# A ten-step graph propagation and an edge attention on one core: three turns of each step start on rows already stored, four last blocks come through a small matrix, dense items run five turns ahead

## What was changed

- **Lists.** `SUM_TILES` 140 to 284 and `SUM_CHUNKS` 2 to 3: chunk 2 (36 rounds of four tiles) is summed instead of folded and comes last. The list of repeats is split: 128 rows for groups 0 and 1, 128 rows for groups 2 to 5, so that each group has one spill item: 349 items and 594 units a step.
- **Lead.** `DENSE_ITERS` 80, and every item runs five turns earlier (`DENSE_LEAD`). The first 23 items of a step (39 units) run in turns 75 to 79 of the step before; those of step 0 run in its turn 0, which has 46 units. Group 5 is updated at turn 75 (store at 77), block 93 still at 76, block 94 at 78, 95 and 96 at 79, 97 at 80.
- **Early turns.** From step 1 on GpSimd waits at the start only for the stores of blocks below 94 (`LATE_FROM`) and of the groups, and for the four late blocks only before turn 3 (`EARLY`). In turns 0 to 2 an edge whose source lies in block 94 or above gathers row 0 with weight 0. Its part comes from four more products a turn, of the late block with a matrix of 128 x up to 174 that holds the weights. The twelve matrices are made in step 0, turns 2 to 15: VectorE writes one-hots, TensorE does six products 128 x 128 x 128, VectorE copies the result.
- **Order on ScalarE.** The planes of the next step's turn 0 are made ahead of the late stores.
- The gathers of the spill rows move from turn 1 to turn 3; an unused way to make planes on VectorE goes.

```diff
-SUM_TILES = 140
+SUM_TILES = 284
+SPILL_OF = (0, 0, 1, 1, 1, 1)
-DENSE_ITERS = 78
+DENSE_ITERS = 80
+DENSE_LEAD = 5
+EARLY = 3
+LATE_FROM = 94
-SUM_CHUNKS = 2
+SUM_CHUNKS = 3
...
-        GROUP_ITEMS[g] += [("spill", g, b) for b in range(SPILL)]
+        GROUP_ITEMS[g] += [("spill", g, SPILL_OF[g])]
...
-        ITEM_AT.append(done_work * DENSE_ITERS // ALL_WORK)
+        at = done_work * DENSE_ITERS // ALL_WORK
+        ITEM_AT.append(at - DENSE_LEAD - (1 if at < DENSE_LEAD else 0))
...
+    def items_in(k, i):
+        if k == 0 and i == 0:
+            return [(0, m) for m in range(LOADS_PER) if ITEM_AT[m] <= 0]
+        here = [(k, m) for m in range(LOADS_PER) if ITEM_AT[m] == i]
+        return here + [(k + 1, m) for m in range(LOADS_PER) if ITEM_AT[m] == i - LOOPS and k + 1 < STEPS]
...
             if k:
-                pool.wait_ge(node_stored, 16 * k * len(UPDATES))
+                pool.wait_ge(node_stored, 16 * k * EARLY_STORES)
+            if k == 1:
+                pool.wait_ge(early_made, 1)
             for i in range(ITERS):
                 n = k * ITERS + i
+                if k and i == EARLY:
+                    pool.wait_ge(late_stored, 16 * k * LATE_STORES)
...
-                if i == 1:
+                if i == EARLY:
...
+                    rows, idx = node_rows[k % 2], src_idx[:, t:t + 1]
+                    if k and i < EARLY:
+                        rows, idx = rows[0:LATE_FROM * P, :], early_idx[:, t - DENSE_TILES:t - DENSE_TILES + 1]
...
             for i in range(LOOPS):
-                expand(k, i)
+                if i or not k:
+                    expand(k, i)
                 if i in GROUP_AT:
                     copy_sum(k, GROUP_AT[i])
-                while k + 1 < STEPS and stored < len(UPDATES) and UPDATES[stored][1] <= (i if i >= DENSE_ITERS else i - 2):
+                if i == LOOPS - 1 and k + 1 < STEPS:
+                    expand(k + 1, 0)
+                while k + 1 < STEPS and stored < len(UPDATES) and UPDATES[stored][1] <= (i if i == LOOPS - 1 else i - 2):
...
+        def late_job(i):
+            n = i - 2
+            if n == 0:
+                early_tables()
+            if n >= 1:
+                dve.wait_ge(late_made, n)
+                a, j = divmod(n - 1, LATE_SRC)
+                to = late_half[j % 2][:, j // 2, a, 0:WIN[a][1]]
+                step(v.tensor_copy(to, banks[:, 3 + (i + 1) % 2, 2 * P:2 * P + WIN[a][1]]))
+            if n < LATE_JOBS:
+                a, j = divmod(n, LATE_SRC)
+                if j == 0:
+                    for s in range(TPI):
+                        t = DENSE_TILES + a * TPI + s
+                        v.tensor_scalar(late_dst[:, s, :], iota_ps, rel[:, t:t + 1], w_tab[:, t:t + 1], ALU.is_equal, ALU.mult)
+                v.tensor_tensor(late_src, iota_ps.unsqueeze(1).broadcast_to([P, TPI, P]), late_rel[:, j, a * TPI:(a + 1) * TPI].unsqueeze(2).broadcast_to([P, TPI, P]), ALU.is_equal).then_inc(late_hots, 1)
...
+        def late_product(i):
+            n = i - 3
+            pe.wait_ge(late_hots, n + 1)
+            if n == LATE_JOBS:
+                return
+            a = n // LATE_SRC
+            for s in range(TPI):
+                at = 2 * P + OFF[a][s // 2]
+                last = mm(banks[:, 3 + (i + 1) % 2, at:at + P], late_src[:, s, :], late_dst[:, s, :], start=s == 0, stop=s == TPI - 1, skip_group_check=True)
+            last.then_inc(late_made, 1)
...
+                if k == 0 and 3 <= i <= 3 + LATE_JOBS:
+                    late_product(i)
...
+                    if k and i < EARLY:
+                        node_ready(k, NB - 1)
+                        for j in range(LATE_SRC):
+                            h = j % 2
+                            last = mm(win[h * D:(h + 1) * D, 0:WIN[i][1]], by_block(k, LATE_FROM + j), late_half[j % 2][:, j // 2, i, 0:WIN[i][1]],
+                                      start=False, stop=j >= LATE_SRC - 2, tile_position=(0, h * D), skip_group_check=True)
```

More of the change, by code:

```diff
@@ L1204, in fast, with windows @@
     low_ni = nat_f[:, 0].bitcast(I32)
+    def windows(first_pair, n, per):
+        win, off = [], []
+        for i in range(n):
+            b = BASE[first_pair + i * per:first_pair + (i + 1) * per]
+            win.append((b[0], min(b[-1] + P, NT) - b[0]))
+            off.append([z - b[0] for z in b])
+            assert b[-1] + P - b[0] <= 256
+        return win, off
+    WIN, OFF = windows(DENSE_TILES // 2, ITERS, TPI // 2)
     carve = Carver()
@@ L1217, in fast @@
     u_of = [u_sb[:, :], u_other]
+    EARLY_TILES = EARLY * TPI
+    LATE_SRC = NB - LATE_FROM
+    LATE_W = max(n for first, n in WIN[:EARLY])
+    early_idx = carve(EARLY_TILES, dt=I32)
+    early_w = carve(EARLY_TILES)
+    early_src = carve(EARLY_TILES)
+    late_rel = carve(LATE_SRC, EARLY_TILES)
+    late_half = [carve(LATE_SRC // 2, EARLY, LATE_W), w_tab[:, 0:LATE_SRC // 2 * EARLY * LATE_W].rearrange("p (j a c) -> p j a c", j=LATE_SRC // 2, a=EARLY)]
+    late_dst = blank[:, 0:TPI * P].rearrange("p (s c) -> p s c", s=TPI)
+    late_src = u_other[:, (NB - TPI * P // D) * D:NB * D].rearrange("p (s c) -> p s c", s=TPI)
+    assert LATE_SRC % 2 == 0 and LATE_SRC // 2 * EARLY * LATE_W <= DENSE_TILES and LATE_W <= 2 * P and LATE_SRC >= 4
     steps_end = carve.at
@@ L1458, in fast @@
     assert len(UPDATED_AT) == NB
+    EARLY_STORES = sum(1 for kind, i, what in UPDATES if kind == "dense" or what[-1] < LATE_FROM)
+    LATE_STORES = len(UPDATES) - EARLY_STORES
+    assert all(kind == "dense" or what[0] >= LATE_FROM or what[-1] < LATE_FROM for kind, i, what in UPDATES)
     ROUNDS = DENSE_TILES // STREAMS
@@ L1723, in run_act, with expand @@
     def run_act(act):
-        def expand(k, i):
-            for m in ITEMS_IN[i]:
+        def expand(step, i):
+            for k, m in items_in(step, i):
                 if ITEMS[m][0] != "pair":
@@ L1733, in expand @@
                 for half in range(2):
-                    if not plane_by_dve(q, half):
-                        nc.scalar.activation(planes[:, q % PLANES, half, :], ring[:, n % SLOTS, :], ACT.Relu, scale=-1.0 if half else 1.0).then_inc(planes_act, 1)
+                    nc.scalar.activation(planes[:, q % PLANES, half, :], ring[:, n % SLOTS, :], ACT.Relu, scale=-1.0 if half else 1.0).then_inc(planes_act, 1)
         def copy_sum(k, g):
@@ L1748, in store @@
             j0, m = blocks[0], len(blocks)
-            act.dma_start(node_rows[(k + 1) % 2][j0 * P:(j0 + m) * P, :].rearrange("(j p) f -> p j f", p=P), by_node(u_of[(k + 1) % 2], j0, j0 + m)).then_inc(node_stored, 16)
+            act.dma_start(node_rows[(k + 1) % 2][j0 * P:(j0 + m) * P, :].rearrange("(j p) f -> p j f", p=P), by_node(u_of[(k + 1) % 2], j0, j0 + m)).then_inc(late_stored if blocks[0] >= LATE_FROM else node_stored, 16)
         for k in range(STEPS):
@@ L2144, in hot_windows @@
                 t = DENSE_TILES + i * TPI + s
-                last = v.tensor_scalar(hot[:, n % 2, s, :], iota_ps, rel[:, t:t + 1], w_tab[:, t:t + 1], ALU.is_equal, ALU.mult)
+                w = early_w[:, t - DENSE_TILES:t - DENSE_TILES + 1] if k and i < EARLY else w_tab[:, t:t + 1]
+                last = v.tensor_scalar(hot[:, n % 2, s, :], iota_ps, rel[:, t:t + 1], w, ALU.is_equal, ALU.mult)
             last.then_inc(hot_made, 1)
@@ L2443, in run_pe @@
                 n = k * ITERS + i
-                for m in ITEMS_IN[i]:
-                    item(k, m)
+                for of, m in items_in(k, i):
+                    item(of, m)
                 free = k * LOOPS + i - 1
```

101 lines of the change are left out of this document (48 added, 53 removed).

## The computation

```python
wn = w * inv_sqrt_out[s] * inv_sqrt_in[d]          # edges and one self loop per node
def step(h, _):                                    # ten times
    agg = segment_sum(h[s] * wn[:, None], d, num_segments=n)
    return 0.9 * agg + 0.1 * feat_0, None
x = layernorm(x + h)
# then, over the same edges, eight heads of eight features:
score = exp(clip(sum(Kh[src] * Qh[dst] * Eh / sqrt(8), -1), -5, 5))
x = layernorm(x + segment_sum(Vh[src] * score, dst))
```

## Where the time went without the edit

| | us |
|---|---|
| median of three runs | 9817.76 |
| the profiled execution | 9812.78 |
| its span, first to last instruction | 9811.0 |
| setup, to the first gather | 1544.1 |
| ten steps, first to last gather | 1544.1 to 7723.2 |
| attention, to the end | about 2080 |

### Its profile

How to read it: one execution, slowest core, us unless ns; L and a number is a source line. 1 busy time by engine, 2 the same in 40 slices (tenths; PEclk the granted TensorE clock), 3 DMA queues, 4 the chain that set the end, 5 groups by cost and what they waited for, 6 DMA issues and landing times.

```text
span 9811.0 us, 144509 instructions
## 1 busy us (share of the span) xinstructions
PE 8199.2 (84%) x50331; PEld 4388.2 (45%) x50331; DVE 4937.7 (50%) x14443; ACT 5555.9 (57%) x7289; POOL 7177.9 (73%) x7703
## 2 busy tenths in 40 slices
PE   4777506999999999999999999999999866666666
PEld 4767402333333333333333333333333465655665
DVE  9999702444444444444344443444434555566666
ACT  2444205777777777777777777777777611111111
POOL 6777777767777777677777777767777577777776
PEclk5555558999999999999999999999999777777676
DMA  9983516999999999999999999989999755555554
GB/s 374 370 312 111 133 0 240 347 312 345 347 309 349 312 343 346 311 349 317 339 348 308 347 322 333 347 309 348 336 317 343 225 151 147 144 145 143 146 144 119
DMA packets 1399247, 2670.74 MB, mean 272 GB/s; under 512 B 684538, under 2 KB 702877, under 8 KB 1398384
## 3 DMA queue, kind: packets, MB, share of 16 engines
q1 hardware_dynamic: 978576, 2245.87, 64.2%
q0 software_dynamic: 248000, 261.74, 11.1%
q10 hardware_dynamic: 171936, 153.78, 5.2%
HBM read 2428.16 MB, written 232.42 MB: 271 GB/s over the span
## 4 chain that ended last, share of the span: by engine, by line
PE 45%; POOL 30%; issue 12%; DVE 9%; DMA 3%; ACT 1%; SPq 0%; DVEq 0%; POOLq 0%; ACTq 0%
PE banks L2410 37%; POOL arena L1679 15%; POOL arena L1663 12%; PE banks L2461 4%; DVE arena L1964 4%; DVE arena L2031 3%; POOL dense L1639 2%; PE banks L2454 1%; POOL dense L1635 1%; DMA arena<-node_rows,src_idx 1%; PE banks L2378 1%; DMA arena<-dense 1%; PE banks L2492 0%; ACT arena L1714 0%; DMA arena<-in_edge_weight_dram 0%
## 5 line engine op out<-in xcount | busy, mean ns | idle before, releaser
L1663 POOL DMA_INDIRECT arena<-node_rows,src_idx x4800 | 4530.1, 944 | 1627.9 <-issue 1450.6
L1735 ACT ACTIVATE arena<-arena 128x1024 f32<-128x1024 f32 x4900 | 4761.6, 1044 | 1690.3 <-DMA arena<-dense 1535.0
L2410 PE MATMUL banks<-arena,u_sb 128*64 128x512 f32 x11760 | 2611.5, 595 | 399.5 <-ACT arena L1735 399.4
L2410 PE MATMUL banks<-arena 128*64 128x512 f32 x12240 | 2714.7, 594 | 19.5 <-ACT arena L1735 19.4
L1679 POOL DMA_INDIRECT arena<-kv_rows,src_idx x1568 | 1486.1, 948 | 548.3 <-issue 477.6
L2410 PEld LDWEIGHTS banks<-arena,u_sb 128*64 128x64 f32 x11760 | 841.3, 138 | 1872.0 <-issue 1784.5
L2145 DVE TENSOR_SCALAR arena<-banks,rel,w_tab 128x128 f32<-128x128 f32 x4800 | 1603.2, 403 | 122.8 <-DVE arena L2162 97.6
L2410 PEld LDWEIGHTS banks<-arena 128*64 128x64 f32 x12240 | 876.5, 137 | 1544.5 <-issue 1461.9
L1639 POOL DMA_INDIRECT dense<-arena x1012 | 984.9, 973 | 381.8 <-issue 323.0
L2378 PE MATMUL banks<-arena 128*128 128x98 f32 x3136 | 720.6, 423 | 354.2 <-ACT arena L1714 342.9
L1814 ACT ACTIVATE banks<-arena 128x64 f32<-128x64 f32 x196 | 44.6, 228 | 1678.0 <-DVEq L2288 1678.0
(11 more groups left out here) (247 smaller groups left out, 5763.4 us busy)
## 6 DMA issues: line engine op xcount, KB each, us to landing
arena<-dense SPq DMA_DIRECT2D x3550, 512.0 KB
dense<-blank SPq DMA_DIRECT2D x10, 13056.0 KB, 108.4
arena<-in_dst_dram SPq DMA_DIRECT2D x195, 512.0 KB
arena<-node_rows,src_idx POOLq DMA_INDIRECT x4800
dense<-blank SPq DMA_DIRECT2D x1, 51200.0 KB, 240.8
arena<-in_edge_attr_dram SPq DMA_DIRECT2D x195, 256.0 KB
x_sb<-key_rows ACTq DMA_DIRECT2D x27, 1792.0 KB, 13.4
u_sb<-key_rows ACTq DMA_DIRECT2D x22, 1792.0 KB
```

Source lines behind the costliest of these rows:

```text
L1663: gp.indirect_dma_start(out=rows_in[:, n % ROWS, s, :], out_offset=None, in_=node_rows[k % 2], in_offset=bass.IndirectOffsetOnAxis(ap=src_ ...
L1735: nc.scalar.activation(planes[:, q % PLANES, half, :], ring[:, n % SLOTS, :], ACT.Relu, scale=-1.0 if half else 1.0).then_inc(planes_act, 1)
L2410: done = mm(banks[h * D:(h + 1) * D, sum_slot(k, g), :], u, rows[:, h * 512:(h + 1) * 512], start=first, stop=last, tile_position=(0, h * ...
```

## Timing with the edit

The edit saved 0.91% of the run time.

The changed kernel takes **9724.83 us**, the median of 4 runs (9724.68 to 9737.83), against 9818.78 for the kernel before on the same chip: ratio 0.9909, 95% interval 0.9892 to 0.9926. It is 89 us faster; 117 were forecast, for 9701. Its profiled span is 9723.2 us against 9811.0, 87.8 less.

The account below looks back on a forecast made before the run. GpSimd's program plus its wait for stores was taken as the bound, TensorE nearly level. -143.6 + 23.5 - 6 + 8 = -118 us, -117 with rounding, gave 9701 us; own range 9683 to 9735, overall 9662 to 9765.

Parts of the forecast that it names:

- What bounds: Steps before the change: GpSimd's own program of 602 us plus its store wait is the period, about 619.5 us.
- Part 1: Steps, lead of five turns and spill items: TensorE needs 598 us, GpSimd 602, so the steps become GpSimd's.
- The rival of TensorE as the bound: Steps: each turn costs TensorE 1% more than summed, its step 604 to 610 us; 9720 to 9775; chance 10%.
- Part 2: Step boundaries, early start: the eight later store waits go, 143.6 us; late stores stay hidden before turn 3.
- Part 3: Step 0, with 46 units in turn 0 and the twelve matrices: step 1 starts later, a loss of 23.5 us.
- Part 4: Kernel end: group 5's update no longer lies between the last window and the last block, 6 us less.
- Part 5: Setup, 144 tiles change kind: +2 for scatter waits and +6 for longer scatters, taken as +8 us.
- the rival of the port: Setup: VectorE compares reading SBUF hold GpSimd, a setup longer by up to 68 us, 9760 us; chance 4%.
- The rival "slower", by the clock: Steps without pauses lose some granted clock; at 0.95 the time is about 9930 us; chance 4%.

Follow-up runs that it names:

- The lists' kernel: The kernel before with the lists alone (chunk 2 summed, split list, six spill items instead of twelve): 9768.32 us, ratio 0.9958.

## Afterwards

### Why the prediction was right, and where its sizes were off

**What bounds.** Right: the period was GpSimd's program and a wait whose length TensorE sets in part. The lists' kernel shows it from the side that I had not thought of when I expected no gain of it: take 5.1 us from TensorE and 5.5 go from the wait.

**Part 1.** Right. TensorE's turn in mid-step is 7.41 us where it catches up (7.41 by the sum) and 7.5 where it has caught up and waits for gathers, and the steps are GpSimd's: 601.8 us apart in a profile with gathers of 944 ns, as said. The rival of TensorE as the bound is out.

**Part 2.** Eight waits went entirely. Two sizes failed. The lag at window 79 was taken as 6 and is 11 to 12, because the data of turn 79 land 11 us after its last gather began. The 5.9 us came from the window of turn 0; in the same boundary of the kernel before, window 79 stands 8.3 us behind its last gather (3386.5 to 3394.82), and the data had landed 0.3 us earlier. And a store was taken to land in 1.7 us, from a boundary at which the loads pause. Beside running loads the kernel before has 6.1 us in the median of 82 stores of 32 KB. With "issued 10 us after GpSimd's start, landed at 12" replaced by issued at 13 to 17 and landed 5 to 11 us after the last issue, the cover to turn 3 at 22.5 us is nearly used up. One of nine boundaries waited in this profile (3.1 us) and five in the second one (10.7 us): that so little was lost is in part luck.

**Part 3.** The loss was 27.3 us, 23.5 forecast. TensorE's side is exact: window 0 comes 52.9 us after the first gather, as forecast, and from there to window 77 it is 589.3 us against 590. Inside that are the matrices' twelve products:

```profile
1732.67 1.60 PE L2506 MATMUL banks<-blank,arena 128*128 128x128 f32 x12
```

at 1.60 us, 1.4 forecast, and 18.4 us in all by the kernel without them. What was short is the landing again: 6.6 us, where 1.7 was taken and 3.5 left in the sum after window 77.

**Part 4.** 3.8 us instead of 6, in a term small beside the spread between executions.

**Part 5.** +16.3 in this profile, +8 forecast, 10 as the mean over thirteen kernels. The scatters waited for landings more than before, 10.6 of the 16.3 us; from the start to 1560 us of the changed kernel:

```profile
POOL dense L1661 <- DMA dense<-arena: 10.4, 5, 3.3
POOL dense L1665 <- DMA dense<-arena: 4.4, 2, 2.4
```

The same two lines held 2.0 and 2.2 us before. The scatter itself hardly changed: 962 ns in the median against 958. So the rival of the port is out for the compares. The Trainium skill ("SBUF — State Buffer", Who interferes with whom) would have a compare hold a scatter for its whole length. The row that fits that rule is another, one VectorE instruction of two SBUF inputs and 6.69 us:

```profile
1188.71 6.69 DVE L2155 TENSOR_TENSOR u_sb<-x_sb,inv_out 128x6272 f32<-128x6272 f32 x1
1188.85 7.96 POOL L1661 DMA_INDIRECT dense<-arena  x1 [0.31 <-issue]
```

beside which one scatter takes 7.96 us instead of 1.54. Here the trace agrees with the rule. Such a scatter stood in the kernel before as well (7.3 us long), so it is no part of the change.

**Where the 30 us went** that lie between -118 and -88: 8.3 setup; 3.8 step 0, the landing; 14.9 between steps 1 and 9, of which 9.6 are the gathers of 947 ns, 3.1 the wait at turn 3, and 2.3 the idle that the earlier trace rows count into waits and that every gather has; 1.0 and 2.2 at the end. The 9.6 belong to that chip or session: the second run of the changed kernel has 9713.41, 12 above the forecast. The rival "slower", by the clock, is out: the granted clock is 1.00 through the boundary into step 1. In some later boundaries it is lower, as here from 2810 to 2850 us,

```profile
2810.00:2850.00 40.00, 35.51 (x196) 14.61 (x194) 12.69 (x46) 24.45 (x25) 30.23 (x33) 0.87 0.90 273
```

and the steps stay 603.0 us apart all the same.

**The range.** The bounds that the sum names add up to 9685 and 9749, not to the 9683 and 9735 that stand there. The result lies inside both. And the clock at which TensorE's step would reach 619.5 us is 598 / 619.5 = 0.965, not 0.967; nothing rests on it.

### What to carry to other kernels

Split a wait into lateness and latency before you price an edit: work saved on the engine that lags shortens the first, and only another dependence (here, turns that need fewer stores) takes away the second. An edit that fills a pause also fills the DMA engines, so take the time of a store or a gather from a stretch with the traffic that there will be, not from the pause, and from the very turn that you mean: the last one may gather other rows than the rest. And a part that costs time alone (the lead, +83 us) can be what makes another part pay, so parts have to be tried in pairs too; the lowest median of the kernels with right results is the changed one with the old sizes of the summed chunks (9696 us), though its interval overlaps that of the changed kernel's second run (9713).

### What the runs showed of the hardware

- A store's landing depends on size and on the traffic beside it. 32 KB: 1.4 us at a boundary where the loads pause, 6.1 us in the median of mid-step (338 GB/s), 3.8 with three load slots (251 GB/s). 256 KB: 2.6 us in a pause, about 7 beside the loads, 14 to 22 where it met the last turn's gathers as well.
- The data of a turn of six gathers land 5.7 to 6.0 us after its last gather began in mid-step, and 2.5 us where no loads run. For turn 79, in which 5.5 gathers of 6 read row 0 in every place, it is 5.2 us without loads, 5.6 to 6.6 where the loads pause, and 10.5 to 12.2 beside running loads; its packets hold 48.5% of the engines in 12 us with 0.18 MB. The gather instruction's own 944 ns on GpSimd show nothing of it.
- The same 4800 gathers took 944 or 945 ns in most profiles and 947 in one, for the same kernel too: 9.6 us over eight steps, more than some parts of this change.
